# Routed experts in place of gated dense experts in a two-layer AdaLN kernel

## The edit

- Layer 0: the router gives each token its two experts. VectorE and TensorE compute the rank of each assignment within its expert. GpSimd scatters each token's row twice into a slot table in device memory (8 indirect DMAs for a chunk, 512 B a row). The table is then read in 23 blocks of 256 slots; each block gathers its 256 rows and the weights of its expert (a row of 4 KB for each partition) with one indirect DMA each, and stores its result. At the end each token gathers its two results (8 indirect DMAs for a chunk), weighs and adds them.
- Layer 1: the same with a fixed table of 640 slots for each of the 8 experts, all weights resident, worked in 16 units of 384 or 256 slots.
- The slot tables are filled with zeros at the start (8 DMAs for table 0, 4 for table 1, and one for the spare rows of the results), and the layer 0 expert weights are copied once from device memory to device memory, to stand together.
- Experts, the shared one too, use plain float32 matmuls, with no split. The shared expert remains dense and runs by chunk.
- Blocks of layer 0 wait for the scatters of all four chunks; chunks of layer 1 wait for the stores of all blocks; likewise in layer 1.

```diff
+        XS0 = dram("slots_0", [SLOTS0, D])
+        YS0 = dram("outs_0", [NB * BLK, D])
+        XS1 = dram("slots_1", [NE * CAP + 2 * T, D])
+        YS1 = dram("outs_1", [NE * CAP + P, D])
+        WC0 = dram("weights_0", [NE * P, 2 * HID])
...
-            def rests_of(ex):
-
-                s, at = ex.slot, slice(ex.at, ex.at + ex.nj)
-                r1 = WRAW[0][ex.q % 2][:, 0:ex.nj * P].rearrange("p (m j) -> p j m", j=ex.nj)
-                r2 = WRAW[1][ex.q % 2][:, 0:ex.nj * P].rearrange("p (j m) -> p j m", j=ex.nj)
-                pool.wait_ge(w_hi, 2 * ex.q + 1)
-                nc.gpsimd.tensor_tensor(W1l[s][:, at, :], r1, W1h[s][:, at, :].bitcast(F32), ALU.subtract)
-                pool.wait_ge(w_hi, 2 * ex.q + 2)
-                note(nc.gpsimd.tensor_tensor(W2l[s][:, at, :], r2, W2h[s][:, at, :].bitcast(F32), ALU.subtract),
-                     w_split, ex.q + 1)
...
-            def add_up(k):
-                st = steps[k]
-                pool.wait_ge(m_gated, k + 1)
-                wait_sum(pool, k - 2)
-                note(nc.gpsimd.tensor_tensor(ACC[:, tk(st.c)], ACC[:, tk(st.c)], MG[k % 2], ALU.add), m_acc, pool_sums(k))
...
+            def gather(dst, src, index, sem):
+                nc.gpsimd.indirect_dma_start(out=dst, out_offset=None, in_=src,
+                                             in_offset=bass.IndirectOffsetOnAxis(ap=index, axis=0)).then_inc(sem, 16)
+
+            def scatter(dst, index, src, sem):
+                nc.gpsimd.indirect_dma_start(out=dst, out_offset=bass.IndirectOffsetOnAxis(ap=index, axis=0),
+                                             in_=src, in_offset=None).then_inc(sem, 16)
+
...
+            def to_slots0(c):
+
+                if c == 0:
+                    pool.wait_ge(z0_in, 16 * 8)
+                pool.wait_ge(b_mod, c + 1)
+                pool.wait_ge(b_rk, c + 1)
+                for t in tiles(c):
+                    for k in range(2):
+                        scatter(XS0, SLI[0][:, t, k:k + 1], HT[:, t, :], xs0_in)
+
+            def block_weights(b):
+
+                if b == 0:
+                    pool.wait_ge(blk_w, 1)
+                    pool.wait_ge(wc_in, 16 * (1 + NJ0))
+                    pool.wait_ge(z0_in, 16 * 8)
+                    pool.wait_ge(z_in, 16 * 5)
+                if b >= 3:
+                    pool.wait_ge(m_out, b - 2)
+                gather(WSLOT[b % 3], WC0, WIX[:, b:b + 1], w_in[b % 3])
+
+            def block_input(b):
+
+                if b == 0:
+                    pool.wait_ge(blk_x, 1)
+                    pool.wait_ge(xs0_in, 16 * 2 * NT)
+                if b >= 3:
+                    pool.wait_ge(m_tp, b - 2)
+                gather(XB0[b % 3], XS0.rearrange("(n i) d -> n (i d)", i=2), GIX[:, b:b + 1], xb_in[b % 3])
+
+            def back0(c):
+
+                if c == 0:
+                    pool.wait_ge(blk_y, 1)
+                    for s in range(3):
+                        pool.wait_ge(y_in[s], 16 * in_slot(NB, s))
+                for t in tiles(c):
+                    for k in range(2):
+                        gather(YG[:, k, t, :], YS0, YIX[0][:, t, k:k + 1], yg_in[c])
+
+            def to_slots1(c):
+
+                if c == 0:
+                    pool.wait_ge(z_in, 16 * 5)
+                pool.wait_ge(e_n2.of[c], e_n2.nth)
+                pool.wait_ge(e_rk, c + 1)
+                for t in tiles(c):
+                    for k in range(2):
+                        scatter(XS1, SLI[1][:, t, k:k + 1], NX[:, t, :], xs1_in)
+
+            def back1(c):
+
+                if c == 0:
+                    pool.wait_ge(e_w, NC)
+                    for s in range(3):
+                        pool.wait_ge(y_in[s], y1_stored(in_slot(NE, s), s))
+                for t in tiles(c):
+                    for k in range(2):
+                        gather(YG[:, k, t, :], YS1, YIX[1][:, t, k:k + 1], yg_in[c])
+
...
+                sp.wait_ge(zeroed, 1)
+                for n in range(8):
+                    load(XS0.rearrange("(q p r) d -> q p (r d)", q=8, p=P)[n], ZT, z0_in)
+                load(WS1[:, :], A["L0_ffn_Ws1"], ws_in)
+                load(WS2[:, :, :], A["L0_ffn_Ws2"].rearrange("(j p) n -> p j n", p=P), ws_in)
+                load(M1[:, :, :], A["L1_ffn_moe_w1"].rearrange("e p n -> p e n"), m_in)
+                load(WC0[:, 0:HID].rearrange("(e p) n -> e p n", p=P), A["L0_ffn_We1"], wc_in)
+                for j in range(NJ0):
+                    load(WC0[:, HID + j * D:HID + (j + 1) * D].rearrange("(e p) n -> e p n", p=P),
+                         A["L0_ffn_We2"].rearrange("e (j p) n -> j e p n", p=P)[j], wc_in)
+                load(M2[:, :, :, :].rearrange("p e j n -> p (e j) n"),
+                     A["L1_ffn_moe_w2"].rearrange("e (j p) n -> p (e j) n", p=P), m_in)
+                for n in range(4):
+                    load(XS1[0:NE * CAP, :].rearrange("(q p r) d -> q p (r d)", q=4, p=P)[n], ZT[:, 0:NE * CAP // 4], z_in)
+                load(YS1[NE * CAP:, :], ZT[:, 0:D], z_in)
+
...
-            def high(n):
-
-                u = own[n]
-                act.wait_ge(m_act, u + 1)
-                if u >= RING:
-                    act.wait_ge(m_out, u + 1 - RING)
-                nc.scalar.activation(AH[:, u % RING, :], A32[:, u % NJ0, :], ACT.Copy).then_inc(m_hi, 1)
...
-                mm(u % 2, W1h[ex.slot][:, w, :][:, j, :], Hh[:, tk(c)], stop=False)
-                mm(u % 2, W1h[ex.slot][:, w, :][:, j, :], Hl[:, tk(c)], start=False, stop=False)
-                mm(u % 2, W1l[ex.slot][:, w, :][:, j, :], Hh[:, tk(c)], start=False).then_inc(m_hid, 1)
...
-                mm(bank, W2h[ex.slot][:, a, :], AH[:, u % RING, :], start=(j == 0), stop=False)
-                mm(bank, W2l[ex.slot][:, a, :], AH[:, u % RING, :], start=False, stop=False)
-                mm(bank, W2h[ex.slot][:, a, :], AL[:, u % RING, :], start=False, stop=(j == ex.nj - 1)).then_inc(m_out, 1)
...
+            def ranks(cso, csp, cn, c):
+
+                pe.wait_ge(cso, c + 1)
+                flat = "p t e -> p (t e)"
+                mm(bx(c), UT[:, :], CSO[:, tsl(c), :].rearrange(flat), stop=False, cols=slice(0, NE * TPC))
+                for d in range(1, TPC):
+                    last = mm(bx(c), ON[:, :], CSO[:, TPC * c:TPC * (c + 1) - d, :].rearrange(flat), start=False,
+                              stop=(c == 0 and d == TPC - 1), cols=slice(NE * d, NE * TPC))
+                if c:
+                    pe.wait_ge(csp, c)
+                    for n in range(TPC):
+                        last = mm(bx(c), ON[:, :], CSP[:, c, :], start=False, stop=(n == TPC - 1), cols=slice(NE * n, NE * (n + 1)))
+                last.then_inc(cn, 1)
...
+                mm(u % 2, WS1[:, j * P:(j + 1) * P], HB[:, tk(c)]).then_inc(s_hid, 1)
...
+            def st_m_tp(b):
+
+                pe.wait_ge(xb_in[b % 3], 16 * (b // 3 + 1))
+                if b == 0:
+                    pe.wait_ge(b_gtc, NC)
+                if b == 1:
+                    pe.wait_ge(s_x, NC)
+                if b >= 2:
+                    pe.wait_ge(m_xt, b - 1)
+                for i in range(2):
+                    last = nc.tensor.transpose(PS[:, bank0(b) + 3, i * P:(i + 1) * P], XB0[b % 3][:, i * P:(i + 1) * P], ID[:, :])
+                last.then_inc(m_tp, 1)
+
+            def st_m_hid(b):
+
+                pe.wait_ge(m_xt, b + 1)
+                pe.wait_ge(w_in[b % 3], 16 * (b // 3 + 1))
+                if b >= 2:
+                    pe.wait_ge(m_act, NJ0 * (b - 1))
+                for j in range(NJ0):
+                    mm(bank0(b) + j // 2, WSLOT[b % 3][:, j * P:(j + 1) * P], XT0[b % 2],
+                       cols=slice((j % 2) * BLK, (j % 2 + 1) * BLK)).then_inc(m_hid, 1)
+
+            def st_m_out(b):
+
+                pe.wait_ge(m_act, NJ0 * (b + 1))
+                if b >= 2:
+                    pe.wait_ge(m_y, b - 1)
+                for i in range(2):
+                    at = slice(i * P, (i + 1) * P)
+                    for j in range(NJ0):
+                        last = mm(bank0(b) + 2, A0[b % 2][:, j, at], WSLOT[b % 3][:, HID + j * D:HID + (j + 1) * D],
+                                  start=(j == 0), stop=(j == NJ0 - 1), cols=at)
+                last.then_inc(m_out, 1)
+
...
+            def st_n_hid(u):
+
+                e, own = unit(u)
+                w = P * len(own)
+                if u == 0:
+                    pe.wait_ge(fold_done, 1)
+                pe.wait_ge(m_xt, units(u + 1))
+                if u >= 2:
+                    pe.wait_ge(m_act, hids(NJ1 * (u - 1)))
+                for j in range(NJ1):
+                    mm(bank0(u) + j, M1[:, e, j * P:(j + 1) * P], XT1[u % 2][:, 0:w], cols=slice(0, w)).then_inc(m_hid, 1)
+
+            def st_n_out(u):
+
+                e, own = unit(u)
+                pe.wait_ge(m_act, hids(NJ1 * (u + 1)))
+                if u >= 2:
+                    pe.wait_ge(m_y, units(u - 1))
+                for n in range(len(own)):
```

(172 more changed lines are left out.)

748 lines of the change are left out of this document (439 added, 309 removed).

## What the kernel has to compute

```python
# layer 0
tg, ti = jax.lax.top_k(gates, K)
tg = jax.nn.softmax(tg / K, axis=-1)
out = jax.nn.silu(xf @ Ws1 + bs1) @ Ws2 + bs2
for e in range(E):
    h = jax.nn.silu(xf @ We1[e] + be1[e]) @ We2[e] + be2[e]
    w = jnp.sum(tg * (ti == e), axis=-1)
    out = out + w[:, None] * h
...
# layer 1
cap = int(np.ceil(N * K / E * CAP_FACTOR))
T = E * cap
valid = within < cap
dst = jnp.where(valid, sorted_exp * cap + within, T)
padded_tokens = jnp.zeros((T, H), x.dtype).at[dst].set(x[order // K], mode='drop')
...
xt = padded_tokens.reshape(E, cap, H)
fc1 = jax.nn.gelu(jnp.einsum('ech,ehf->ecf', xt, moe_w1))
fc2 = jnp.einsum('ecf,efh->ech', fc1, moe_w2).reshape(T, H)
```

## Baseline

| | before |
|---|---|
| time, median of 3 runs | 539.49 us (537.52 to 540.93) |
| the profiled execution: its time | 539.35 us |
| the profiled execution: its span | 537.6 us |
| mean granted TensorE clock | 0.949 of full speed |
| TensorE matmuls busy | 447.6 us (83%) |
| VectorE busy | 459.9 us (86%) |
| ScalarE busy | 377.1 us (70%) |
| GpSimd busy | 250.1 us (47%) |
| DMA moved | 35.11 MB, mean 65 GB/s |
| chain that ended last | PE 44%, DVE 42%, issue 7% |

### Its profile

How to read it: one execution, slowest core, us unless ns; L and a number is a source line. 1 busy time by engine, 2 the same in 40 slices (tenths; PEclk the granted TensorE clock), 3 DMA queues, 4 the chain that set the end, 5 groups by cost and what they waited for, 6 DMA issues and landing times.

```text
span 537.6 us, 6621 instructions
## 1 busy us (share of the span) xinstructions
PE 447.6 (83%) x1819; PEld 317.7 (59%) x1819; DVE 459.9 (86%) x1158; ACT 377.1 (70%) x632; POOL 250.1 (47%) x194
## 2 busy tenths in 40 slices
PE   3459899899999999877978998797689765769994
PEld 3224466676667665555657886555556544646863
DVE  6995678895679998998997689998998999878896
ACT  1035498688877995887678998857689555459980
POOL 2044002553345513763685458527766746351451
PEclk9969899999999998999999999989889898679998
DMA  4521002232212112301121221013133111013323
GB/s 125 121 103 40 1 1 68 73 99 69 64 28 104 51 41 60 99 22 39 59 78 41 78 89 49 20 41 101 40 98 97 61 38 62 1 40 98 120 94 101
DMA packets 30606, 35.11 MB, mean 65 GB/s; under 512 B 7650, under 2 KB 17322, under 8 KB 30570
## 3 DMA queue, kind: packets, MB, share of 16 engines
q1 hardware_dynamic: 30570, 34.70, 21.7%
HBM read 33.51 MB, written 1.18 MB: 65 GB/s over the span
## 4 chain that ended last, share of the span: by engine, by line
PE 44%; DVE 42%; issue 7%; POOL 3%; ACT 2%; DMA 1%; DVEq 0%; ACTq 0%; POOLq 0%
PE PS L812 42%; DVE AL L1300 12%; DVE XN L1092 5%; DVE ST L1073 3%; PE PS L817 2%; DVE RM L1324 1%; DVE MV L1076 1%; DVE RM L1326 1%; DVE AH L1296 1%; DVE RB L1347 1%; ACT RM L729 1%; DVE RB L1412 1%; DVE I L1264 1%; DVE RB L1225 1%; DVE Hl L1240 1%
## 5 line engine op out<-in xcount | busy, mean ns | idle before, releaser
L1300 DVE TENSOR_TENSOR AL<-RM,AH 128x512 fp32r<-128x512 f32 x208 | 181.7, 895 | 27.5 <-ACT AH L742 26.0
L619 POOL TENSOR_TENSOR ACC<-ACC,RM 128x512 f32<-128x512 f32 x53 | 82.4, 1557 | 109.2 <-DVE RM L1324 77.9
L729 ACT ACTIVATE RM<-PS,B 128x512 f32<-128x512 f32 x144 | 97.5, 683 | 39.4 <-PE PS L812 29.9
L742 ACT ACTIVATE AH<-RM 128x512 fp32r<-128x512 f32 x184 | 115.1, 630 | 6.0 <-PE PS L812 1.9
L812 PE MATMUL PS<-AH,w2h 128*128 128x512 f32 x208 | 93.2, 448 | 27.6 <-DVE AL L1300 24.9
L812 PE MATMUL PS<-Hh,w1h 128*128 128x512 f32 x208 | 91.0, 438 | 9.1 <-ACT RM L732 4.2
L812 PE MATMUL PS<-AL,w2h 128*128 128x512 f32 x208 | 84.2, 405 | 0.0
L812 PE MATMUL PS<-AH,w2l 128*128 128x512 f32 x208 | 83.8, 403 | 0.0
L812 PE MATMUL PS<-Hl,w1h 128*128 128x512 f32 x208 | 83.5, 401 | 0.0
L812 PE MATMUL PS<-Hh,w1l 128*128 128x512 f32 x208 | 83.3, 400 | 0.0
L584 POOL TENSOR_TENSOR RS<-VE,MH 128x4 f32<-128x4 f32 x32 | 39.7, 1241 | 81.9 <-DVE VE L1084 64.5
(11 more groups left out here) (214 smaller groups left out, 696.8 us busy)
## 6 DMA issues: line engine op xcount, KB each, us to landing
RM<-gate_rows SPq DMA_DIRECT2D x64, 256.0 KB, 3.2
wraw<-in_L_ffn_We_dram SPq DMA_DIRECT2D x32, 256.0 KB, 2.8
wraw<-in_L_ffn_moe_w_dram SPq DMA_DIRECT2D x32, 128.0 KB, 2.1
X<-in_L_attn_x3d_dram SPq DMA_DIRECT2D x4, 256.0 KB, 3.0
wraw<-in_L_ffn_Ws_dram SPq DMA_DIRECT2D x4, 256.0 KB, 2.8
out_dram<-X SPq DMA_DIRECT2D x4, 256.0 KB, 3.0
RM<-in_L_wmod_dram SPq DMA_DIRECT2D x2, 384.0 KB, 3.8
LW<-in_L_attn_W_dram SPq DMA_DIRECT2D x2, 256.0 KB, 3.3
```

The costliest lines, as they stand in the source:

```text
L619: note(nc.gpsimd.tensor_tensor(ACC[:, tk(st.c)], ACC[:, tk(st.c)], MG[k % 2], ALU.add), m_acc, pool_sums(k))
L729: nc.scalar.activation(A32[:, u % NJ0, :], PS[:, u % 2, :], ACT.Silu, bias=B1[:, 1 + st.ex.e, j:j + 1]).then_inc(m_act, 1)
L742: nc.scalar.activation(AH[:, u % RING, :], A32[:, u % NJ0, :], ACT.Copy).then_inc(m_hi, 1)
L1300: V.tensor_tensor(AL[:, r, :], A32[:, u % NJ0, :], AH[:, r, :].bitcast(F32), ALU.subtract).then_inc(m_lo, 1)
```

## Measured

The edit cost 14.6% of the run time.

| | before | after |
|---|---|---|
| time, median | 539.96 us (537.52 to 540.93, 4 runs) | 617.9 us (616.25 to 622.09, 4 runs) |
| the profiled execution: its time, its span | 539.35, 537.6 us | 617.01, 615.3 us |
| mean granted TensorE clock | 0.949 | 0.752 |
| TensorE, VectorE busy | 447.6, 459.9 us | 351.1, 238.1 us |
| ScalarE, GpSimd busy | 377.1, 250.1 us | 167.9, 255.1 us |

The changed kernel is slower by a ratio of 1.146 (95% interval 1.139 to 1.153), 78 us. Every engine but GpSimd has less to do, and VectorE about half of it (238.1 against 459.9 us). First the page of the changed kernel: busy time, the granted clock in 40 slices, the software-driven DMA queue, and the shares of the chain that ended last, by engine and by line.

A forecast was written before the change was run, and what follows sets the result against it. Where the change acts, TensorE and VectorE together were taken as the bound (447.6 and 459.9 of 537.6 us busy). Terms 300 + 126 + 25 + 40 + 10 + 11 = 512 us, less some overlap: 503 us, range 450 to 565.

The forecast's parts named there:

- Expert work on TensorE: Routed expert matmuls: layer 0's 23 blocks at 3.84 us each take 88 us, layer 1's 8 experts 38 us, together 126 us.
- 25 us for transposes and filling: Expert stretches: transposes and pipeline fill add 25 us to the 126 us of routed matmuls.
- The routed experts stand alone, between barriers: Both layers: all chunks scattered before the first block, all blocks stored before layer 1; 126 us of experts become serial.
- Stages of both layers in 300 us: Stages of both layers, with the start: latency chains over five engines, 210 us of VectorE at 70% busy, 300 us.
- the landings: Four DMA landings of about 2.8 us each, 11 us in the sum.
- Row moves at 50 us: GpSimd's indirect DMAs, priced at 1.24 us: 32 gathers at the very end 40 us, layer 1's first 8 10 us.
- The start counted in the 300 us, and the loads taken as free: Kernel start: included in the 300 us for both layers' stages; the sum has no separate term for loads.
- The forecast's own case for a slower kernel: Zeros and copied weights hold first scatters and GpSimd, block weights late, less stage overlap: 60 to 90 us more; slower, 0.23.
- The weights of the blocks, which that case also feared: Layer 0's blocks: weights, 512 KB for each block, arrive later than TensorE needs them; part of the 60 to 90 us.
- Its last reason, stages that overlap less: Stages overlap less than the forecast thinks; part of the 60 to 90 us more, about 580 us.

## Afterwards

### Why the prediction was wrong

The main cause of the slowdown is the price and the place of the 128 indirect row moves on GpSimd. Each holds GpSimd for 0.95 us and is followed by a gap of 0.30 us before the next, and they stand where the stages or the end wait for them: before the first block, at both ends of layer 1's stages and in their midst, and at the end of the kernel. With the same row moves as plain DMAs of SyncE, at fixed addresses and so without the routing, the kernel took 531.6 us instead of 617.9, and so was 1.4% faster than the kernel before; with plain DMAs still issued by GpSimd, in the same order, it took 550.2 us. A second, separate cause is the load of layer 1's expert weights behind the zero fills: with it in front the kernel took 589.7 us. With that load in front and SyncE's plain moves together it took 511.5 us.

The forecast was 503 us, from 450 to 565, and faster. Step by step:

- **Expert work on TensorE: right.** Forecast were 88 us for 23 blocks and 38 us for eight experts, with 25 us for transposes and filling. In the changed kernel the blocks took 95 us (189.4 to 284.4) and the units of layer 1 42 us (521.0 to 563.0), 137 against 151 us.
- **The routed experts stand alone, between barriers: right.** In both expert stretches VectorE is busy for 17% or less.
- **Stages of both layers in 300 us, as 210 us of VectorE at 70% busy: too short.** With both costs out of the way, 160 us passed before the first block and 190 us between the last store of a block and layer 1's first unit, 350 us together. VectorE was busy for 210 us of them, as forecast, but that is 60%, not 70%. The forecast had some 320 us for these stretches, with 10 us of gathers and the landings, so the stages are roughly 30 us of the miss. The kernel before with fourteen of its expert computations left out gives a similar length, 343 us up to its last stage.
- **Row moves at 50 us (32 gathers at the end, the first 8 of layer 1): this step failed.** The price of one came out, 1.24 us against 1.25 measured, but by luck: it was taken from a small arithmetic operation of GpSimd, and the 1.25 us are 0.95 us of issue and a gap of 0.30. What was missing is the other 88 moves, which the forecast put at nothing without a reason. GpSimd had time to spare on average, 41% busy in the changed kernel; but it works through its list in order, and the stages need it for their roots and modulations: the gathers of chunks 2 and 3 stand before the work of chunks 0 and 1, and the scatters of chunks 0 and 1 before that of chunks 2 and 3. A modulation whose input was ready at 412.7 us ran at 427.3. With plain moves of SyncE layer 1's stages took 192 us instead of 236 and the first block began 13 us earlier: 57 us outside the end, where the forecast had 10. The end took 52 us, and 26 with plain moves.
- **The start counted in the 300 us, and the loads taken as free: missed.** The forecast's own case for a slower kernel, at 580 us, named the zero fills, but as a hold on the first scatters. They held a weight load instead, 23.5 us of TensorE's wait until 79 us; with the load in front the kernel took 28 us less. The weights of the blocks, which that case also feared, were never late once the blocks ran. Its last reason, stages that overlap less, was partly right, and its 580 us was nearer than the forecast.
- **The clock was not forecast at all.** In the stages of layer 1 the granted clock is 0.50 to 0.64, half speed for most of it, the 1.2 GHz level, where it was 0.949 on the mean before. TensorE was busy for 5 to 61% of those stretches. With a filler matmul behind each of 68 stages the clock rose to 0.88 in two of the stretches, and layer 1's stages took 236 us as without it; what the clock gave back and what the fillers cost cannot be told apart there. TensorE is about 42 us of the chain of waits in these stages, so by estimate the clock is worth at most 21 us. The Trainium skill ("TensorE: Matmul & The Clock Gate", Part 1: The HAM clock gate) says that the array's clock follows how busy it has lately been; by that rule, this trace agrees in its direction.

The Trainium skill ("DMA: Bandwidth & Descriptors", SWDGE vs HWDGE vs iDMA) explains that DMAs issued by GpSimd have their descriptors computed in software on its own cores, and those of SyncE by hardware, which it calls "faster setup but less flexible". The runs agree: 0.55 us for a plain DMA by GpSimd and 0.43 us by SyncE. The larger step, from 0.55 us to 0.95 and a gap of 0.30, comes with the indirect form, in the same places of the same list. Fixed addresses came with the plain form; their median landing was only 0.4 us shorter. Why the gap is there, no run shows.

In the balance against the kernel before: leaving out 168 of its 208 expert blocks (six matmuls each) saves 183 us (539.1 to 356.2). At 0.236 us for each matmul these blocks are 238 us of matmuls, so by estimate 55 us of them were hidden beside the stages. The routed kernel spends 137 us in its expert stretches, which hardly any stage work overlaps, and pays for its row moves and barriers on top. This is the likely reason why a kernel with half the VectorE work gains only 5% once both costs are gone; no run puts the overlap back.

### What to carry to other kernels

Price every indirect DMA on the engine that issues it, not only those at an end: where the engine works in order and the chains of other tasks pass through it, a batch of moves is a stretch of the kernel, however idle that engine is on average. Before giving up overlap for less work, measure the part that was overlapped by itself: with both costs gone, 350 of 509 us went by before the first block and in the stages of layer 1, where a saving in the routed experts changes nothing. And look at what stands in a load queue ahead of the first thing that someone waits for.

### What the runs showed that was not expected

- An indirect DMA of 128 rows of 512 B takes the same GpSimd time as one of 128 rows of 4 KB (0.97 to 1.00 us against 0.94 us on the mean), so fewer and longer rows are moved at the same price of issue.
- Back-to-back indirect DMAs on GpSimd leave 0.30 us between them; plain ones on the same engine leave none.
- SyncE was itself held up while issuing the large fills and copies. Issues that take 0.43 us otherwise took up to 9.3 us, while the DMA engines were 93% busy at 334 GB/s. So a share of the chain put down to a queue can be time in which its engine was held while it issued. What held it, no run shows.
